# Integer products in pairs, dequantizing one tile later, and three products left for the tail

## The chip, the cores and the metric

The kernel runs on one core of a Trainium2 chip. The metric is the device time of one execution in microseconds; the time of a kernel is the median of its runs. A profile is one more execution, recorded instruction by instruction; its span runs from the first to the last instruction of the program.

## The reference, cut to what matters

```python
def reference(x, cond_8, W_base, b_base, As, Bs, rhs):      # x (16, 512, 512), rhs (512, 512)
    y = einsum('btc,oc->bto', x, W_base) + b_base
    h = einsum('btc,erc->bter', x, As)                       # 8 experts of rank 16
    y = y + 2.0 * einsum('bter,eor,be->bto', h, Bs, cond_8)
    y_scale = max(absmax(y, axis=2), 1e-12) / 127            # one scale per token
    r_scale = max(absmax(rhs, axis=0), 1e-12) / 127          # one scale per output column
    q_y, q_r = round(y / y_scale), round(rhs / r_scale)      # clipped to int8
    return x + int32(q_y @ q_r) * y_scale * r_scale
```

## The kernel before, in words

The experts are folded into one weight matrix per batch (16 batches b); each batch has 512 tokens, cut into NT = 4 tiles of 128. There are 64 tiles, numbered j = 4b + t; the batch parity s picks one of two buffers. All engines run the same list of passes, one pass per tile, written out for two batches (n = 4s + t from 0 to 7) and looped by `pairs` (L134): the first pair of batches and the last one stand outside the loop, with their own conditions (`first`, `last`).

In the pass of tile j the engines do this, each in its own order:

- **PE (TensorE)**: `fold` (L246, three matmuls at L250 to L252) makes chunk t of the next batch's weights in w_ps; `product` (L262, twelve matmuls at L277, L280, L283) multiplies the token tile with the weights in float32r, high and low halves apart, into y_ps[t % 2]; `int8_product` (L299, four bf16 matmuls at L303) multiplies the integers of tile j - 3 (LAG = 3) with those of the second weight matrix, f_q, into z_ps[t % 2]. It waits for the transposed integers (q_t_in) and for the dequantizing of the tile two before (z_set).
- **DVE (VectorE)**: `weights` (L496) adds the base weights to the fold, `dequantize` (L518, the instruction at L523) scales z_ps of tile j - 4 into z, `weights_lo` (L500, at L502) makes the low half of the weights; `rows` (L505) adds the bias (L508), takes the absolute maximum of each token (L510), and makes the scale and its reciprocal. Once in four passes it gates A for the batch after the next (`gate_a`, L479).
- **ACT (ScalarE)**: `quantize` (L403) of tile j - 1, `weights_hi` (L386), `integers` (L408, to bf16) of tile j - 1, and `tokens_hi` (L398), the high half of the next batch's tokens.
- **POOL (GpSimd)**: `tokens_lo` (L616, at L618) and once in four passes `gated_a_lo` (L611, at L613); `add_residual` (L621, at L627) adds x to tile j - 4 and writes out_sb.
- **SP (SyncE)**, the queue of all DMAs: `transpose_q` (L186) of tile j - 1; in the pass of t = 0 the load of a batch of transposed tokens (xt), the store of the second half of an older batch, and the load of x_res for the residual of this batch; in the pass of t = 2 a store of a first half. Each DMA stands behind waits on SP, in order.

y_max, y_scale and y_inv have a column for each of four tiles.

**The head.** The first pair's passes 0 to 2 also quantize the second weight matrix; f_q is written half by ACT (L431) and half by DVE (L581), from z_ps[0] and z_ps[1], and PE waits for both halves (f_q_set) ahead of the first integer product, in pass 3 (L356). Fold 8, in pass 4, waits for the low half of the gated A of batch 2 (a_lo_set, L345). DVE and POOL make xt_hi and xt_lo of batch 1 here (L589, L618).

**The tail.** The integers of tiles 62 and 63 aren't transposed by DMA: PE transposes them (`last_transposes`, L290) and ACT takes them to q_t (L415). Behind the product of tile 63 PE does, in the kernel before: the transposes of tile 62, the integer products 60, 61, 62 (the last into w_ps[0], L366), the transposes of tile 63, and product 63 in two halves (L373, into w_ps[1] and y_ps[0]). DVE dequantizes 60, 61 and 62; POOL adds the residual of these; the two halves of tile 63 are dequantized (L602) and added (L605) by DVE, each followed by its store. DVE's L602 waits until POOL has added tile 61, since it writes the same half of z.

Of the kernel before, what the change touches and what calls it, by code (L numbers as in the profile page):

```python
# [4 lines left out]
P = 128  # L5


def adaln_ffn_kernel(nc, x, x_t, cond, w_base_t, bias, lora_a, lora_b, ffn_w_t, out):
# [15 lines left out]
    PAIRS = B // 2  # L24
    TILES = B * NT
    PT = 2 * NT
    LAG = 3
    LORA_SCALE = 32.0 / 16
# [9 lines left out]
    with ctx:  # L38
        def sb(name, shape, dt=fp32):
            return ctx.enter_context(nc.sbuf_tensor(name, shape, dt))  # L40
# [41 lines left out]

        y_max = sb("y_max", [P, NT])
        y_scale = sb("y_scale", [P, NT])
        y_inv = sb("y_inv", [P, NT])
# [60 lines left out]
        def _(sp):  # L146
            def load_xt(b, s):
                sp.dma_start(xt[:, s], x_t[bass.ds(b, 1)].rearrange("b (p k) t -> (b p) k t", k=KC)
                             ).then_inc(xt_in[s], 16)
# [41 lines left out]
            def pair(i, first, last):  # L191
                for s in range(2):
                    b = 2 * i + s
                    for t in range(NT):
                        j = NT * b + t
                        n = NT * s + t
                        if not (first and n == 0 or last and n == PT - 1):
                            transpose_q(j - 1, (t - 1) % NT)
                        if t == 0:
                            if not last:  # L200

                                wait(sp, xt_hi_set, NT * b + NT)
                                wait(sp, xt_lo_set, NT * b + NT)
                                if first and s == 0:
                                    sp.wait_ge(y_mm, 1)
# [16 lines left out]
            last_rows = out[B - 1].rearrange("(p t) n -> p t n", t=NT)  # L222
            for t in range(NT - 1):
                sp.wait_ge(out_set, TILES - NT + t + 1)
                sp.dma_start(last_rows[:, t], out_sb[:, 1, t]).then_inc(last_stored[t], 16)
            for h in range(2):
                cols = slice(h * N // 2, (h + 1) * N // 2)
                sp.wait_ge(last_out_set, h + 1)
                sp.dma_start(last_rows[:, NT - 1, cols], out_sb[:, 1, NT - 1, cols]
                             ).then_inc(last_stored[NT - 1 + h], 16)  # L230

# [7 lines left out]
        def _(pe):  # L239
# [125 lines left out]
            for k in range(KO):  # L365
                mm = nc.tensor.matmul(w_ps[0][:], q_t[:, 2, k], f_q[:, k], start=(k == 0), stop=(k == KO - 1))  # L366
            mm.then_inc(z_mm, 1)
            last_transposes(1, NT - 1)

            pe.wait_ge(last_q_t_set, 2)  # L370
            for h in range(2):
                for k in range(KO):
                    mm = nc.tensor.matmul((w_ps[1] if h == 0 else y_ps[0])[:, 0:N // 2], q_t[:, NT - 1, k],  # L373
                                          f_q[:, k, h * N // 2:(h + 1) * N // 2],
                                          start=(k == 0), stop=(k == KO - 1))
                mm.then_inc(z_mm, 1)


        @block.scalar
        def _(act):  # L380
# [21 lines left out]

            def quantize(j, t):  # L403
                wait(act, y_inv_set, j + 1)
                nc.scalar.activation(q[:, t % 2], y_ps[t % 2][:], ACT.Copy, bias=MAGIC + Q_OFF,  # L405
                                     scale=y_inv[:, t:t + 1]).then_inc(q_set, 1)

# [39 lines left out]
            def pair(i, first, last):  # L447
                for s in range(2):
                    b = 2 * i + s
                    for t in range(NT):  # L450
# [4 lines left out]
                        if not (first and n <= 1):  # L455
                            quantize(j - 1, (t - 1) % NT)
                        if not (last and s == 1):
# [14 lines left out]
            take_last_transposed(0, NT - 2)  # L472
            quantize(TILES - 1, NT - 1)
            take_last_transposed(1, NT - 1)
# [3 lines left out]
        def _(dve):  # L478
# [25 lines left out]

            def rows(j, t):  # L505

                wait(dve, y_mm, j + 1)
                nc.vector.tensor_tensor(y_ps[t % 2][:], y_ps[t % 2][:], bias_all[:], ALU.add).then_inc(y_set, 1)  # L508
                wait(dve, y_set, j + 1)
                nc.vector.tensor_reduce(y_max[:, t:t + 1], y_ps[t % 2][:], AX.X, ALU.max,  # L510
                                        apply_absolute_value=True).then_inc(y_max_set, 1)
                wait(dve, y_max_set, j + 1)
                nc.vector.tensor_scalar(y_scale[:, t:t + 1], y_max[:, t:t + 1], TINY, 1.0 / INT8_MAX,
                                        ALU.max, ALU.mult).then_inc(y_scale_set, 1)
                wait(dve, y_scale_set, j + 1)
                nc.vector.reciprocal(y_inv[:, t:t + 1], y_scale[:, t:t + 1]).then_inc(y_inv_set, 1)  # L516

            def dequantize(j, t, ps=None):  # L518
# [4 lines left out]
                nc.vector.scalar_tensor_tensor(z[:, t % 2], (ps or z_ps[t % 2])[:], y_scale[:, t:t + 1], f_scale[:],  # L523
                                               ALU.mult, ALU.mult).then_inc(z_set, 1)
# [27 lines left out]
            def pair(i, first, last):  # L552
                for s in range(2):
                    b = 2 * i + s
                    for t in range(NT):
# [22 lines left out]
                        rows(j, t)  # L578
                        if first and n == 2:
# [16 lines left out]
            dve.wait_ge(x_in[1], 16 * PAIRS)  # L596
            dve.wait_ge(stored[3], 16 * (PAIRS - 1))
            t = NT - 1
            for h in range(2):
                cols = slice(h * N // 2, (h + 1) * N // 2)  # L600
                dve.wait_ge(z_mm, TILES + h)
                nc.vector.scalar_tensor_tensor(z[:, t % 2, cols], (w_ps[1] if h == 0 else y_ps[0])[:, 0:N // 2], y_scale[:, t:t + 1],  # L602
                                               f_scale[:, cols], ALU.mult, ALU.mult).then_inc(z_set, 1)
                dve.wait_ge(z_set, TILES + h)
                nc.vector.tensor_tensor(out_sb[:, 1, t, cols], z[:, t % 2, cols], x_res[:, 1, t, cols], ALU.add  # L605
                                        ).then_inc(last_out_set, 1)
# [3 lines left out]
        def _(pool):  # L610
# [9 lines left out]

            def add_residual(j, i, s, t):  # L621
# [5 lines left out]
                nc.gpsimd.tensor_tensor(out_sb[:, s, t], z[:, t % 2], x_res[:, s, t], ALU.add).then_inc(out_set, 1)  # L627

# [40 lines left out]
            for t in range(NT - 1):  # L669
                add_residual(TILES - NT + t, PAIRS - 1, 1, t)  # L670

# [33 lines left out]
```

## Time and profile before

| | before |
|---|---|
| runs shown | 299.84, 301.54, 301.85 us; median 301.54 |
| the profiled execution | 301.27 us, of which its span is 299.5 |
| PE matmul busy | 286.8 us (96% of the span), 1224 instructions |
| DVE busy | 250.1 us (83%) |
| ACT busy | 156.8 us (52%) |
| POOL busy | 182.0 us (61%) |
| DMA | 61.47 MB, mean 205 GB/s |
| granted clock of TensorE | 0.995 on the mean |

A busy share is the part of the span in which an engine has an instruction running; matmuls overlap, so their busy time is no sum of their durations. What decides is the chain that ended last, and for each stretch the wait that ends last there.

### The profile page before, as it was taken

To read this page: it belongs to the slowest core of one execution; us is meant where nothing else is said; L and a number is where in the kernel's file an instruction comes from. 1 tells how busy PE (TensorE), PEld (TensorE's weight loads), DVE (VectorE), ACT (ScalarE), POOL (GpSimd) and SP (SyncE) were. 2 spreads that over 40 slices of the span, in tenths; PEclk is the share of its full clock that TensorE was granted. 3 is DMA by queue.
4 is the path that set the end of the run, shared out by engine and by line. 5 is a ranking of instruction groups with operands and counts; after the bars stand their busy time and mean duration, and the time that the engine had idled before them with its cause. 6 is when DMAs were issued, how large, how long until landed. Compare 5 with 4: busy or idle time off the path is not lost.

```text
span 299.5 us, 4425 instructions
## 1 busy us (share of the span) xinstructions
PE 286.8 (96%) x1224; PEld 202.6 (68%) x1246; DVE 250.1 (83%) x479; ACT 156.8 (52%) x274; POOL 182.0 (61%) x150
## 2 busy tenths in 40 slices
PE   6989899999999999999999999999999999999991
PEld 2367577777777777777777777777777777777760
DVE  1798899888888888888889888888979888888664
ACT  3438565556546554654655465456546545654330
POOL 2425468665765767576566757656685665656334
PEclk9999999999999999999999999999999999999997
DMA  6995153694929579392957949295874939473683
GB/s 174 347 417 166 38 175 105 181 307 95 350 71 315 158 216 274 92 354 67 336 132 213 277 114 358 44 336 128 256 234 123 350 61 334 115 245 105 205 200 140
DMA packets 47081, 61.47 MB, mean 205 GB/s; under 512 B 35168, under 2 KB 37472, under 8 KB 43104
## 3 DMA queue, kind: packets, MB, share of 16 engines
q1 hardware_dynamic: 47072, 61.36, 68.4%
q8 instruction: 4, 0.07, 0.1%
q14 instruction: 5, 0.04, 0.0%
HBM read 36.45 MB, written 16.78 MB: 178 GB/s over the span
## 4 chain that ended last, share of the span: by engine, by line
PE 88%; DVE 7%; issue 1%; DMA 1%; POOL 1%; ACT 1%; SPq 0%; POOLq 0%; DVEq 0%
PE y_ps L280 19%; PE y_ps L277 19%; PE y_ps L283 18%; PE z_ps L303 17%; PE w_ps L252 4%; PE w_ps L251 4%; PE w_ps L250 4%; PE w_ps L243 2%; DMA b_raw<-lora_b_dram 1%; DVE y_max L510 1%; DVE y_ps L508 1%; POOL out_sb L627 1%; DVE w_lo L493 1%; DVE w_lo L502 1%; DVE f_max L529 1%
## 5 line engine op out<-in xcount | busy, mean ns | idle before, releaser
L618 POOL TENSOR_TENSOR xt_lo<-xt,xt_hi 128x512 fp32r<-128x512 f32 x60 | 76.8, 1282 | 88.7 <-ACT xt_hi L401 84.6
L405 ACT ACTIVATE q<-y_ps,y_inv 128x512 f32<-128x512 f32 x64 | 44.1, 688 | 118.3 <-DVE y_inv L516 118.3
L277 PE MATMUL y_ps<-w_hi,xt_hi 128*128 128x512 f32 x252 | 99.8, 396 | 0.0
L280 PE MATMUL y_ps<-w_lo,xt_hi 128*128 128x512 f32 x252 | 99.3, 394 | 0.0
L283 PE MATMUL y_ps<-w_hi,xt_lo 128*128 128x512 f32 x252 | 98.0, 389 | 0.0
L627 POOL TENSOR_TENSOR out_sb<-z,x_res 128x512 f32<-128x512 f32 x63 | 81.5, 1294 | 9.7 <-DVE z L523 9.7
L508 DVE TENSOR_TENSOR y_ps<-y_ps,bias_all 128x512 f32<-128x512 f32 x64 | 44.7, 698 | 28.0 <-PE y_ps L283 28.0
L303 PE MATMUL z_ps<-f_q,q_t 128*128 128x512 bf16 x226 | 59.1, 381 | 2.7 <-DVE f_q L581 1.3
L277 PEld LDWEIGHTS y_ps<-w_hi,xt_hi 128*128 128x128 f32 x252 | 47.3, 188 | 11.8
L283 PEld LDWEIGHTS y_ps<-w_hi,xt_lo 128*128 128x128 f32 x252 | 47.3, 188 | 10.8
L280 PEld LDWEIGHTS y_ps<-w_lo,xt_hi 128*128 128x128 f32 x252 | 47.3, 188 | 10.5
L510 DVE TENSOR_REDUCE y_max<-y_ps 128x1 f32<-128x512 f32 x64 | 44.3, 692 | 2.2
L523 DVE SCALAR_TENSOR_TENSOR z<-z_ps,y_scale,f_scale 128x512 f32<-128x512 f32 x62 | 46.0, 743 | 0.0
L498 DVE TENSOR_TENSOR w_ps<-w_ps,w_base 128x512 f32<-128x512 f32 x60 | 41.8, 697 | 1.3 <-issue 1.2
L502 DVE TENSOR_TENSOR w_lo<-w_ps,w_hi 128x512 fp32r<-128x512 f32 x60 | 41.4, 689 | 1.5 <-ACT w_hi L390 1.3
L303 PEld LDWEIGHTS z_ps<-f_q,q_t 128*128 128x128 bf16 x248 | 19.4, 98 | 31.8 <-issue 15.2
L412 ACT ACTIVATE q_int<-q 128x512 bf16<-128x512 f32 x62 | 39.2, 633 | 0.1
L390 ACT CAST w_hi<-w_ps 128x512 fp32r<-128x512 f32 x60 | 35.2, 587 | 5.1 <-DVE w_ps L498 5.0
L250 PE MATMUL w_ps<-b_hi,a_hi 128*128 128x512 f32 x60 | 34.9, 582 | 1.2 <-DVE w_lo L493 0.7
L401 ACT CAST xt_hi<-xt 128x512 fp32r<-128x512 f32 x56 | 34.2, 610 | 0.0
L252 PE MATMUL w_ps<-b_hi,a_lo 128*128 128x512 f32 x60 | 23.9, 399 | 0.0
L251 PE MATMUL w_ps<-b_lo,a_hi 128*128 128x512 f32 x60 | 23.6, 394 | 0.0
(56 smaller groups left out, 153.0 us busy)
## 6 DMA issues: line engine op xcount, KB each, us to landing
x_res<-x_in_dram SPq DMA_DIRECT2D x16, 1024.0 KB, 9.3
xt<-x_t_dram SPq DMA_DIRECT2D x15, 1024.0 KB, 6.3
out_dram<-out_sb SPq DMA_DIRECT2D x30, 512.0 KB, 4.3
w_base<-w_base_t_dram SPq DMA_DIRECT2D x4, 256.0 KB, 5.2
xt<-x_t_dram SPq DMA_DIRECT2D x4, 256.0 KB, 6.3
f_raw<-ffn_w_t_dram SPq DMA_DIRECT2D x4, 256.0 KB, 6.8
q_t<-q_int SPq DMA_TRANSPOSE x62, 2.4
out_dram<-out_sb SPq DMA_DIRECT2D x3, 256.0 KB, 2.5
```

The lines of the kernel that those rows point to most:

```text
L250: nc.tensor.matmul(ps[:], a_chunk(a_hi, s, k), b_hi[:], start=True, stop=False)
L277: nc.tensor.matmul(ps[:], hi, w_hi[:, s, k], start=(k == 0), stop=False)
L280: nc.tensor.matmul(ps[:], hi, w_lo[:, s, k], start=False, stop=False)
L283: mm = nc.tensor.matmul(ps[:], lo, w_hi[:, s, k], start=False, stop=(k == KC - 1))
L303: mm = nc.tensor.matmul(z_ps[t % 2][:], q_t[:, t, k], f_q[:, k], start=(k == 0), stop=(k == KO - 1))
L405: nc.scalar.activation(q[:, t % 2], y_ps[t % 2][:], ACT.Copy, bias=MAGIC + Q_OFF, scale=y_inv[:, t:t + 1]).then_inc(q_set, 1)
L502: nc.vector.tensor_tensor(w_lo[:, s, k], w_ps[k % 2][:], w_hi[:, s, k].bitcast(fp32), ALU.subtract).then_inc(w_lo_set, 1)
L508: nc.vector.tensor_tensor(y_ps[t % 2][:], y_ps[t % 2][:], bias_all[:], ALU.add).then_inc(y_set, 1)
L510: nc.vector.tensor_reduce(y_max[:, t:t + 1], y_ps[t % 2][:], AX.X, ALU.max, apply_absolute_value=True).then_inc(y_max_set, 1)
L523: nc.vector.scalar_tensor_tensor(z[:, t % 2], (ps or z_ps[t % 2])[:], y_scale[:, t:t + 1], f_scale[:], ALU.mult, ALU.mult).then_inc(z_set, 1)
L618: nc.gpsimd.tensor_tensor(xt_lo[:, s, k], xt[:, s, k], xt_hi[:, s, k].bitcast(fp32), ALU.subtract).then_inc(xt_lo_set, 1)
L627: nc.gpsimd.tensor_tensor(out_sb[:, s, t], z[:, t % 2], x_res[:, s, t], ALU.add).then_inc(out_set, 1)
```

## The change

`LAG` is 4. In every pass with an even t, PE does two integer products in a row, of tiles j - 4 and j - 3; in passes with an odd t it does none. Pass 62 does only product 58, so products 59, 60 and 61 are done behind the last token product. DVE dequantizes, and POOL adds, tile j - 5 instead of j - 4. y_max, y_scale and y_inv get eight columns. SP issues the stores, and the load of x_res, one tile later (t = 1 and t = 3); the load of xt stays at t = 0. In the tail product 61 goes to w_ps[0], 62 to w_ps[1], the halves of 63 to y_ps[0] and t_ps[0]; tiles 61 and 62 are dequantized into a new buffer, z_last, and the residual of tile 62 is added by DVE instead of POOL.

```diff
-    LAG = 3
+    LAG = 4
...
+        z_last = sb("z_last", [P, 2, N])
...
-                        if t == 0:
-                            if not last:
-
-                                wait(sp, xt_hi_set, NT * b + NT)
...
-                                load_xt(b + 2, s)
-                            if not first:
-
-                                wait(sp, out_set, NT * b - NT)
-                                store(b - 2, s, 1)
-                                load_x(b, s)
-                        if t == 2 and not (first and s == 0):
+                        if t == 0 and not last:
+
+                            wait(sp, xt_hi_set, NT * b + NT)
...
+                            load_xt(b + 2, s)
+                        if t == 1 and not first:
+
+                            wait(sp, out_set, NT * b - NT)
+                            store(b - 2, s, 1)
+                            load_x(b, s)
+                        if t == 3 and not (first and s == 0):
...
-                        if not (first and n < LAG):
-                            int8_product(j - LAG, b if t == LAG else b - 1, (t - LAG) % NT)
+                        if t % 2 == 0 and not (first and n < LAG):
+                            int8_product(j - LAG, b - 1, t)
+                            if not (last and n == PT - 2):
+                                int8_product(j - LAG + 1, b - 1, t + 1)
 
             pairs(pe, pair)
-            int8_product(TILES - 3, B - 1, 1)
-
-            pe.wait_ge(last_q_t_set, 1)
...
-            last_transposes(1, NT - 1)
...
+            int8_product(TILES - 5, B - 2, NT - 1)
+            int8_product(TILES - 4, B - 1, 0)
+
+            def last_int8_product(t, ps, cols=slice(0, N)):
...
+            pe.wait_ge(q_t_in[1], 16 * B)
+            last_int8_product(1, w_ps[0])
+            last_transposes(1, NT - 1)
+            pe.wait_ge(last_q_t_set, 1)
+            last_int8_product(2, w_ps[1])
+
+            pe.wait_ge(last_q_t_set, 2)
+            last_int8_product(3, y_ps[0], slice(0, N // 2))
+            last_int8_product(3, t_ps[0], slice(N // 2, N))
...
-                        if not first or n >= NT:
-                            dequantize(j - NT, t)
+                        if not first or n > LAG:
+                            dequantize(j - LAG - 1, (n - LAG - 1) % PT)
...
             pairs(dve, pair)
-            for j in range(TILES - 4, TILES - 1):
-                dequantize(j, j % NT, w_ps[0] if j == TILES - 2 else None)
-
-            dve.wait_ge(out_set, TILES - 2)
...
+            dequantize(TILES - 5, 3)
+            dequantize(TILES - 4, 4)
+            last_dequantize(z_last[:, 0], w_ps[0], 1, TILES - 2)
...
+            last_dequantize(z_last[:, 1], w_ps[1], 2, TILES - 1)
+            dve.wait_ge(z_set, TILES - 1)
+            nc.vector.tensor_tensor(out_sb[:, 1, 2], z_last[:, 1], x_res[:, 1, 2], ALU.add).then_inc(last_out_set, 1)
+            dve.wait_ge(out_set, TILES - 4)
             for h in range(2):
...
-                        if not first or n >= NT:
-                            add_residual(j - NT, i if s else i - 1, 1 - s, t)
+                        if not first or n > LAG:
+                            d = (n - LAG - 1) % PT
+                            add_residual(j - LAG - 1, i if n > LAG else i - 1, d // NT, d % NT)
 
             pairs(pool, pair)
-            for t in range(NT - 1):
-                add_residual(TILES - NT + t, PAIRS - 1, 1, t)
+            add_residual(TILES - 5, PAIRS - 1, 0, 3)
+            add_residual(TILES - 4, PAIRS - 1, 1, 0)
+            add_residual(TILES - 3, PAIRS - 1, 1, 1, z_last[:, 0])
```

## Rows read from the trace of the kernel before

**Rows 1.** The page's chain that ended last, share of the span by engine.

```profile
PE 88%; DVE 7%; issue 1%; DMA 1%; POOL 1%; ACT 1%; SPq 0%; POOLq 0%; DVEq 0%
```

**Rows 2.** PE's waits: us in total, times, longest us.

```profile
PE z_ps L303 <- DVE f_q L581: 1.3, 1, 1.3
...
PE w_ps L373 <- ACT q_t L419: 0.7, 1, 0.7
```

**Rows 3.** PE timeline of a pass in the middle: start us, us, instruction.

```profile
101.93 0.39 PE L251 MATMUL w_ps<-b_lo,a_hi 128*128 128x512 f32 x1
...
104.93 0.39 PE L283 MATMUL y_ps<-w_hi,xt_lo 128*128 128x512 f32 x1
...
106.27 0.39 PE L251 MATMUL w_ps<-b_lo,a_hi 128*128 128x512 f32 x1
```

**Rows 4.** PE timeline of the tail: integer products in a row.

```profile
289.24 1.89 PE L303 MATMUL z_ps<-f_q,q_t 128*128 128x512 bf16 x8
290.97 1.03 PE L366 MATMUL w_ps<-f_q,q_t 128*128 128x512 bf16 x4
```

**Rows 5.** DVE timeline of a pass in the middle (the bracket: idle before it).

```profile
101.02 0.70 DVE L508 TENSOR_TENSOR y_ps<-y_ps,bias_all 128x512 f32<-128x512 f32 x1 [0.55 <-PE y_ps L283]
...
103.39 0.74 DVE L523 SCALAR_TENSOR_TENSOR z<-z_ps,y_scale,f_scale 128x512 f32<-128x512 f32 x1
...
105.36 0.70 DVE L508 TENSOR_TENSOR y_ps<-y_ps,bias_all 128x512 f32<-128x512 f32 x1 [0.53 <-PE y_ps L283]
```

**Rows 6.** Timelines of PE, POOL and DVE in the head.

```profile
29.93 0.39 PE L283 MATMUL y_ps<-w_hi,xt_lo 128*128 128x512 f32 x1
...
36.83 0.39 PE L251 MATMUL w_ps<-b_lo,a_hi 128*128 128x512 f32 x1
...
29.43 1.28 POOL L613 TENSOR_TENSOR a_lo<-a_gated,a_hi 128x512 fp32r<-128x512 f32 x1
31.74 2.66 POOL L618 TENSOR_TENSOR xt_lo<-xt,xt_hi 128x512 fp32r<-128x512 f32 x2 [1.03 <-DVE xt_hi L589]
...
43.78 0.74 DVE L523 SCALAR_TENSOR_TENSOR z<-z_ps,y_scale,f_scale 128x512 f32<-128x512 f32 x1
```

**Rows 7.** Timelines of DVE and POOL in the tail.

```profile
289.20 0.70 DVE L508 TENSOR_TENSOR y_ps<-y_ps,bias_all 128x512 f32<-128x512 f32 x1 [1.17 <-PE y_ps L283]
...
290.93 1.41 DVE L523 SCALAR_TENSOR_TENSOR z<-z_ps,y_scale,f_scale 128x512 f32<-128x512 f32 x2
...
294.37 0.48 DVE L602 SCALAR_TENSOR_TENSOR z<-w_ps,y_scale,f_scale 128x256 f32<-128x256 f32 x1 [0.41 <-POOL out_sb L627]
294.89 0.95 DVE L605 TENSOR_TENSOR out_sb<-z,x_res 128x256 f32<-128x256 f32 x1
...
296.27 0.43 DVE L605 TENSOR_TENSOR out_sb<-z,x_res 128x256 f32<-128x256 f32 x1
...
291.85 3.71 POOL L627 TENSOR_TENSOR out_sb<-z,x_res 128x512 f32<-128x512 f32 x3 [2.45 <-DVE z L523]
```

**Rows 8.** DMA issues (KB each, us to landing; all, then near 279.7, 262.8, 281.5) and timelines.

```profile
x_res<-x_in_dram SPq DMA_DIRECT2D x16, 1024.0 KB, 9.3
...
x_res<-x_in_dram SPq DMA_DIRECT2D x1, 1024.0 KB, 7.3
...
x_res<-x_in_dram SPq DMA_DIRECT2D x1, 1024.0 KB, 5.9
...
q_t<-q_int SPq DMA_TRANSPOSE x1, 6.2
...
277.84 1.19 SPq L189 DMA_TRANSPOSE q_t<-q_int  x1
...
279.70 0.43 SPq L152 DMA_DIRECT2D x_res<-x_in_dram  x1
281.49 4.99 SPq L189 DMA_TRANSPOSE q_t<-q_int  x2
...
278.26 0.70 DVE L508 TENSOR_TENSOR y_ps<-y_ps,bias_all 128x512 f32<-128x512 f32 x1 [1.17 <-PE y_ps L283]
```

More of the change, by code:

```diff
@@ L198, in pair @@
                             transpose_q(j - 1, (t - 1) % NT)
-                        if t == 0:
-                            if not last:
-                                wait(sp, xt_hi_set, NT * b + NT)
-                                wait(sp, xt_lo_set, NT * b + NT)
-                                if first and s == 0:
-                                    sp.wait_ge(y_mm, 1)
-                                load_xt(b + 2, s)
-                            if not first:
-                                wait(sp, out_set, NT * b - NT)
-                                store(b - 2, s, 1)
-                                load_x(b, s)
-                        if t == 2 and not (first and s == 0):
+                        if t == 0 and not last:
+                            wait(sp, xt_hi_set, NT * b + NT)
+                            wait(sp, xt_lo_set, NT * b + NT)
+                            if first and s == 0:
+                                sp.wait_ge(y_mm, 1)
+                            load_xt(b + 2, s)
[4 more added lines that the diff above has]
+                        if t == 3 and not (first and s == 0):
                             wait(sp, out_set, NT * b - NT // 2)
@@ L357, in pair @@
                             pe.wait_ge(f_q_set, 2)
-                        if not (first and n < LAG):
-                            int8_product(j - LAG, b if t == LAG else b - 1, (t - LAG) % NT)
+                        if t % 2 == 0 and not (first and n < LAG):
+                            int8_product(j - LAG, b - 1, t)
+                            if not (last and n == PT - 2):
+                                int8_product(j - LAG + 1, b - 1, t + 1)
             pairs(pe, pair)
-            int8_product(TILES - 3, B - 1, 1)
-            pe.wait_ge(last_q_t_set, 1)
-            for k in range(KO):
-                mm = nc.tensor.matmul(w_ps[0][:], q_t[:, 2, k], f_q[:, k], start=(k == 0), stop=(k == KO - 1))
-            mm.then_inc(z_mm, 1)
-            last_transposes(1, NT - 1)
-            pe.wait_ge(last_q_t_set, 2)
-            for h in range(2):
+            int8_product(TILES - 5, B - 2, NT - 1)
+            int8_product(TILES - 4, B - 1, 0)
+            def last_int8_product(t, ps, cols=slice(0, N)):
                 for k in range(KO):
-                    mm = nc.tensor.matmul((w_ps[1] if h == 0 else y_ps[0])[:, 0:N // 2], q_t[:, NT - 1, k],
-                                          f_q[:, k, h * N // 2:(h + 1) * N // 2],
+                    mm = nc.tensor.matmul(ps[:, 0:cols.stop - cols.start], q_t[:, t, k], f_q[:, k, cols],
                                           start=(k == 0), stop=(k == KO - 1))
                 mm.then_inc(z_mm, 1)
+            pe.wait_ge(q_t_in[1], 16 * B)
[6 more added lines that the diff above has]
+            last_int8_product(3, t_ps[0], slice(N // 2, N))
         @block.scalar
@@ L472, in _ @@
             take_last_transposed(0, NT - 2)
-            quantize(TILES - 1, NT - 1)
+            quantize(TILES - 1, PT - 1)
             take_last_transposed(1, NT - 1)
@@ L503, in weights_lo, with rows, dequantize @@
                                         ALU.subtract).then_inc(w_lo_set, 1)
-            def rows(j, t):
+            def rows(j, n):
+                y = y_ps[n % 2]
                 wait(dve, y_mm, j + 1)
-                nc.vector.tensor_tensor(y_ps[t % 2][:], y_ps[t % 2][:], bias_all[:], ALU.add).then_inc(y_set, 1)
+                nc.vector.tensor_tensor(y[:], y[:], bias_all[:], ALU.add).then_inc(y_set, 1)
                 wait(dve, y_set, j + 1)
-                nc.vector.tensor_reduce(y_max[:, t:t + 1], y_ps[t % 2][:], AX.X, ALU.max,
+                nc.vector.tensor_reduce(y_max[:, n:n + 1], y[:], AX.X, ALU.max,
                                         apply_absolute_value=True).then_inc(y_max_set, 1)
                 wait(dve, y_max_set, j + 1)
-                nc.vector.tensor_scalar(y_scale[:, t:t + 1], y_max[:, t:t + 1], TINY, 1.0 / INT8_MAX,
+                nc.vector.tensor_scalar(y_scale[:, n:n + 1], y_max[:, n:n + 1], TINY, 1.0 / INT8_MAX,
                                         ALU.max, ALU.mult).then_inc(y_scale_set, 1)
                 wait(dve, y_scale_set, j + 1)
-                nc.vector.reciprocal(y_inv[:, t:t + 1], y_scale[:, t:t + 1]).then_inc(y_inv_set, 1)
-            def dequantize(j, t, ps=None):
+                nc.vector.reciprocal(y_inv[:, n:n + 1], y_scale[:, n:n + 1]).then_inc(y_inv_set, 1)
+            def dequantize(j, n):
                 if isinstance(j, int) and j == 0:
@@ L522, in dequantize @@
                 wait(dve, out_set, j - 1)
-                nc.vector.scalar_tensor_tensor(z[:, t % 2], (ps or z_ps[t % 2])[:], y_scale[:, t:t + 1], f_scale[:],
+                nc.vector.scalar_tensor_tensor(z[:, n % 2], z_ps[n % 2][:], y_scale[:, n:n + 1], f_scale[:],
                                                ALU.mult, ALU.mult).then_inc(z_set, 1)
@@ L577, in pair @@
                             weights_lo(j + NT, 1 - s, t)
-                        rows(j, t)
+                        rows(j, n)
                         if first and n == 2:
@@ L626, in add_residual @@
                 wait(pool, z_set, j + 1)
-                nc.gpsimd.tensor_tensor(out_sb[:, s, t], z[:, t % 2], x_res[:, s, t], ALU.add).then_inc(out_set, 1)
+                nc.gpsimd.tensor_tensor(out_sb[:, s, t], z[:, t % 2] if z_from is None else z_from, x_res[:, s, t],
+                                        ALU.add).then_inc(out_set, 1)
             nc.gpsimd.memset(ones[:], 1.0).then_inc(ones_set, 1)
```

37 lines of the change are left out of this document (21 added, 16 removed).

## The prediction

> **What bounds the kernel now.** I read the chain of waits first, then PE's waits, then the timelines of the three stretches that the change touches. In the chain PE holds 88% of the span [rows 1]: the reader sees that whatever saves time has to shorten PE's stream or the ends before and after it. PE's waits then show that between head and tail it waits for nothing; two of its waits matter here, 1.3 us for f_q ahead of the first integer product and 0.7 us for q_t ahead of the last one [rows 2]. The PE timeline of one steady pass shows the stream itself: from one L251 to the next 106.27 - 101.93 = 4.34 us [rows 3], with 15 wide matmuls (3 of the fold, 12 of the product) and 4 bf16 ones (the integer product). The tail is different: behind the last product VectorE, POOL and the output DMAs hold the chain.
>
> I work against the profiled execution: 301.27 us, span 299.5 and 1.77 around it. The median of the runs, 301.54, is 0.27 above it; I add the change to the median. The runs shown spread over 2 us, so a difference under 1% (3.0 us) can't be told from none.
>
> **Part by part.**
>
> *Two integer products in a row.* The number of matmuls stays. What goes is the change between wide and bf16 work. From L251 at 101.93 to the last L283 at 104.93 are 13 steps: 0.231 us each [rows 3]. Eight bf16 matmuls in a row take 290.97 - 289.24 = 1.73, so 0.216 each and 0.865 for a product [rows 4]. A pass by these is 15 x 0.231 + 0.865 = 4.33; measured are 4.34. The switch into bf16 and back thus costs 0.013 us; the 10 ns steps of the records leave it between 0 and 0.03. Before, products 0 to 59 each stand between wide matmuls (60 groups); after, 29 pairs and one single do (30). Removed: 30 x 0.013 = 0.4 us (0 to 0.9), all on PE's stream, so on the path.
>
> *Cover in the steady passes.* PE's stretches now alternate: from the end of an even tile's product to the odd one's 8 x 0.216 + 15 x 0.231 = 5.2 us, from the odd one's to the next even one's 3.47. VectorE needs 105.36 - 101.02 - 0.53 idle = 3.81 a pass [rows 5], so it is 0.35 late for each even tile, and makes that good in the long stretch. Who waits: the second product of a pair writes the z_ps that the dequantizing of an odd tile must have read in the same pass. Counted from the odd tile's bias add, that dequantize ends at 103.39 + 0.74 - 101.02 = 3.11, and the second product starts at 3.47 - 0.2 (bias adds start that long after PE's stream has passed on: 105.36 against 105.16) + 0.87 = 4.14. That leaves 1.0 us: cost nothing. Transposes: the due time of an odd tile's product is three tiles on as before, an even one's four. The store and x_res load that SP issues one tile later stay one tile behind adds that are one tile later too; nothing behind them in SP's queue is due sooner.
>
> *The head.* LAG 4 takes away the wait for f_q. Next late is the low half of the gated A: PE's third product streams out at 29.93 + 0.23 = 30.16, the POOL subtraction for fold 8 ends at 29.43 + 1.28 = 30.71 [rows 6]. Then 3 x 0.231 of fold, and product 4 reaches its last matmul at 30.76 + 0.69 + 11 x 0.231 = 33.99, but its xt_lo comes at 31.74 + 2.66 = 34.40. So it ends near 34.68, two integer products run to 36.41, and the second matmul of the next fold starts at 36.64, where it stood at 36.83: 0.19 saved, not 1.3. Then a new wait: VectorE is still behind here. Its second dequantize in pass 6 keeps its place at 43.78 + 0.74 = 44.52 [rows 6], while PE wants to start integer product 3 at 36.41 + 2 x 3.47 + 0.87 = 44.22. Stall 0.35 with the semaphore. Head: +0.2 us (-0.5, if VectorE catches up in time and POOL is earlier; +0.6, if it is later than the rows say). From pass 8 on I find no wait.
>
> *The tail.* Product 59 moves behind the last token product, which therefore ends 0.87 earlier. Let zero be its bias add (L508, before at 289.20) [rows 7]. Before, products 60, 61 and 62 filled the time until the last quantizing; after, 59, 60, 61 do, with the same length, and 62 goes into the 0.7 us in which PE waited for q_t. So the last product is done at the same distance from zero. VectorE: dequantize 59 at +1.73 (as L523 at 290.93), 60 to +3.14, 61 to +3.8, 62 behind its product at +3.9 to +4.65. Then comes an add that POOL did before, 512 wide, on VectorE. POOL meanwhile adds 59, 60, 61 at 3.71/3 = 1.24 each from +2.65, to +3.9, +5.1, +6.35: three adds as before, but 0.8 later than the three that started at 291.85. The 256-wide add took 0.95 beside POOL's last add, which ended at 291.85 + 3.71 = 295.56, 0.28 before it; free, it took 0.43 [rows 7]. So VectorE's add waits for POOL. If it goes in between POOL's second and third, it ends at +5.7, POOL ends at +6.9, the half-wide steps (0.48 + 0.43 each, the first add again behind POOL) at +8.0. If it waits for the third, it ends at +6.9 and the halves at +8.6. Before, the end stood at 296.27 + 0.43 - 289.20 = +7.5. The tail from zero is longer by 0.5 in the one case (0.3 without a bunching of the last stores) and by 1.1 in the other, less 0.2 as halves no longer wait for POOL: 0.3 to 0.9. I take 0.6, for no row shows VectorE between two POOL adds that follow without a gap.
>
> The Trainium skill ("SBUF — State Buffer", section "Who interferes with whom") says that a VectorE instruction with two SBUF inputs and a GpSimd one that reads SBUF exclude each other for the whole instruction, and that the order of issue decides. By that rule VectorE's add, issued before POOL's third, goes in between, and the sum would be 0.1 lower; the trace agrees on the blocking (0.95 against 0.43) and shows nothing on the order.
>
> *Sum:* -0.4 (switches) + 0.2 (head) - 0.87 (product 59) + 0.6 (tail) = -0.47. Ends: -0.9 - 0.5 - 0.87 + 0.3 = -2.0 and 0 + 0.6 - 0.87 + 0.9 = +0.6.
>
> **The rivals.**
>
> *The last x_res load stands in front of tile 61.* SP issues it one tile later, behind the transpose of tile 60. That transpose is issued 281.49 - 278.26 = 3.23 after the tile's bias add, the load 279.70 - 277.84 = 1.86 after a transpose [rows 8]. Tile 60's bias add is at zero - (3 x 2.77 + 3 x 0.865) = -10.9, so the load goes out at -5.8. A transpose behind it landed 281.49 + 6.2 - 279.70 - 7.3 = 0.7 after it, and product 61 is due at +1.77: it decides when the load takes over 6.9 us. The rows have 5.9, 7.3 and, as the median of all, 9.3 [rows 8]. With 7.3 PE is 0.4 late, which the tail's POOL chain swallows; with 9.3 it is 2.4 late, the two last products and dequantizes with it, and the end comes 1.4 later than forecast: +0.9 on before, 302.4. Against it: 9.3 was seen where an xt load went ahead, and the last pair has none.
>
> *VectorE falls behind in every pair.* If the margin of 1.0 us is used up, PE waits once a pair at the second product. Each 0.15 us over costs 29 x 0.15 = 4.4 us: 305.5. For it: the 0.35. Against it: 1.1 us of idle time a pair.
>
> *The switch costs a weight load.* If a load of 0.1 us is exposed at each change, 30 go: -3.0 and 298.5. Against it: the 4.33 of 4.34 above.
>
> *Nothing is gained.* The tail gives back all that product 59 brought, and the switches are free: 301.5.
>
> **How the numbers follow.** Forecast 0.55: 301.54 - 0.47 = 301.1 us. Load in front of tile 61: 0.20. Nothing: 0.14. Weight load: 0.06. VectorE behind: 0.05. The first three lie within 1%; of the fourth most is over 1% faster (0.05), of the fifth most over 1% slower (0.04): within 1% is 0.91. The likeliest case with its bounds spans 299.5 to 302.1; with the load in front of tile 61 at 302.4 I give 299.3 to 302.5.
>
> **What would show it.** Right: a pair of passes of 8.67 us instead of 8.68; no PE wait for f_q, one of some 0.6 for a_lo and one of some 0.35 for z in pass 6; the last token product about 1 us earlier; VectorE's 512-wide add in the tail at over 1 us. Wrong: PE waits in the loop, a pair under 8.6, or PE waiting for tile 61's q_t in the tail.

## The result, and the profile after

The changed kernel takes 298.74 us (median of 22 runs, 297.97 to 300.52); the kernel before, run beside it, 299.94 (22 runs, 299.23 to 301.86). The ratio is 0.9949 with an interval of 0.9932 to 0.9966: 0.51% faster, some 1.5 us (1.0 to 2.0); the medians alone are 1.2 apart. The class within 1% was right, and so was the sign, but the gain is three times the forecast 0.47 us, and 298.74 lies under the range. A second reason for that is the base: the forecast was added to 301.54, the median of three runs, and over 22 runs the kernel before takes 1.6 us less. The profiled execution took 300.10 us, against 301.27 before. What the budget below leaves out is the start, which moves from profile to profile: the bias add of tile 0 stood between 14.4 and 17.5 us in the profiles of this study, so stages are compared from one bias add to another.

The page after, its span, PE and the chain by engine (for [rows 1]):

```profile
span 298.4 us, 4447 instructions
PE 286.1 (96%) x1230; PEld 204.5 (69%) x1246; DVE 250.6 (84%) x480; ACT 158.3 (53%) x274; POOL 180.8 (61%) x149
PE 76%; DVE 15%; issue 3%; DMA 3%; ACT 1%; DVEq 0%; SPq 0%
```

PE's share of the chain fell from 88% to 76% though PE works as before. The reason is in PE's waits, after (for [rows 2]):

```profile
PE w_ps L251 <- issue: 0.5, 1, 0.5
PE z_ps L304 <- DVE z L530: 0.2, 1, 0.2
...
PE w_ps L370 <- DMA q_t<-q_int: 0.2, 1, 0.2
```

The wait for f_q is gone, and the last product's wait for q_t from ACT too. One wait of 0.2 us for z has come, and through it the chain is followed back along VectorE for the whole head. A share of the chain says through which engine the end is traced, not what the engine costs.

The bias adds, one for each tile: the row of the line over the whole span, after and then before (first and last start):

```profile
L515 DVE TENSOR_TENSOR y_ps<-y_ps,bias_all x64: 682/691/700, 17.5 to 287.2; 128x512 f32<-128x512 f32 x64
```

```profile
L508 DVE TENSOR_TENSOR y_ps<-y_ps,bias_all x64: 681/699/700, 17.0 to 289.2; 128x512 f32<-128x512 f32 x64
```

From the first to the last are 269.7 us after and 272.2 before: 2.5 less. From the last to the end of the span are 298.4 - 287.2 = 11.2 after, 10.3 before: 0.9 more. So the loop gave more than forecast, and the tail took back more. Finer, with tiles 9 and 60 as marks: DVE timeline after, then before:

```profile
58.29 0.70 DVE L515 TENSOR_TENSOR y_ps<-y_ps,bias_all 128x512 f32<-128x512 f32 x1 [0.39 <-PE y_ps L284]
...
276.35 0.70 DVE L515 TENSOR_TENSOR y_ps<-y_ps,bias_all 128x512 f32<-128x512 f32 x1 [0.24 <-PE y_ps L284]
```

```profile
57.62 0.70 DVE L508 TENSOR_TENSOR y_ps<-y_ps,bias_all 128x512 f32<-128x512 f32 x1 [0.25 <-PE y_ps L283]
```

Tile 60 stood at 278.26 before [rows 8].

| stretch, us | before | after | difference | forecast |
|---|---|---|---|---|
| tile 0 to tile 9 (head) | 40.7 | 40.8 | +0.2 | +0.2 |
| tile 9 to tile 60 | 220.64 | 218.06 | -2.58 | -0.87 (product 59) and most of -0.4 |
| tile 60 to tile 63 | 10.9 | 10.9 | -0.1 | the rest |
| last bias add to the end | 10.3 | 11.2 | +0.9 | +0.6 |

Up to tile 60 PE does one integer product fewer than before. Without its 0.87 the middle is shorter by 1.71, over the 25 pairs that lie in it: 0.068 each. The cadence of PE shows the same. One fold matmul of every pass, 49 passes in a row (its line from the first start to the last), after and before (for [rows 3]):

```profile
L252 PE MATMUL w_ps<-b_lo,a_hi x49: 394/394/396, 63.5 to 270.2; 128*128 128x512 f32 x49
```

```profile
L251 PE MATMUL w_ps<-b_lo,a_hi x49: 394/394/394, 62.9 to 271.2; 128*128 128x512 f32 x49
```

After: 206.7/24 = 8.613 us a pair. Before: 208.3/48 = 4.340 a pass, 8.679 a pair. The difference is 0.067 a pair, where the forecast had 0.013.

Where these 0.067 sit: PE timeline of one pair, after (two integer products end ahead of the first line):

```profile
106.57 0.39 PE L252 MATMUL w_ps<-b_lo,a_hi 128*128 128x512 f32 x1
...
107.73 0.39 PE L278 MATMUL y_ps<-w_hi,xt_hi 128*128 128x512 f32 x1
...
109.77 0.40 PE L251 MATMUL w_ps<-b_hi,a_hi 128*128 128x512 f32 x1
...
110.94 0.39 PE L284 MATMUL y_ps<-w_hi,xt_lo 128*128 128x512 f32 x1
```

The wide matmuls don't keep one spacing. From 106.57 to 107.73 are 5 steps of 0.232; from there to 109.77 are 9 steps, 2.04/9 = 0.2267. The next pass has no bf16 group, and yet its first five steps, from 109.77 to 110.94, are 0.234 each on the mean: the fold itself starts a short slow stretch. The trace of before had this too. One more line of the pass in [rows 3]:

```profile
104.25 0.39 PE L283 MATMUL y_ps<-w_hi,xt_lo 128*128 128x512 f32 x1
```

From 101.93 to 104.25 are 10 steps of 0.232, and from 104.25 to 104.93 are 3 of 0.227. In a pass of before ten or more of the wide matmuls stand in the slow stretch behind the bf16 group. The prediction took the mean of slow and settled, 0.231, for the undisturbed spacing. Against 15 x 0.2267 = 3.400 and 0.216 for a bf16 matmul [rows 4], a pass of before is 4.340 - 3.400 - 0.864 = 0.076 too long.

### The profile page after: what moved, and what is told of

It is laid out like the page before. It is cut to its first block, busy times and chain, and to the rows that moved or that the text cites. A ratio compares the mean times of both kernels' runs of the same rounds, so it can differ in the third digit from the quotient of the medians.

```text
span 298.4 us, 4447 instructions
## 1 busy us (share of the span) xinstructions
PE 286.1 (96%) x1230; PEld 204.5 (69%) x1246; DVE 250.6 (84%) x480; ACT 158.3 (53%) x274; POOL 180.8 (61%) x149
## 4 chain that ended last, share of the span: by engine, by line
PE 76%; DVE 15%; issue 3%; DMA 3%; ACT 1%; DVEq 0%; SPq 0%
PE z_ps L304 16%; PE y_ps L281 15%; PE y_ps L284 15%; PE y_ps L278 15%; PE w_ps L251 4%; PE w_ps L253 4%; PE w_ps L252 4%; DVE y_max L517 3%; DVE y_ps L515 3%; PE w_ps L244 2%; DMA q_t<-q_int 2%; DVE z L530 2%; DMA b_raw<-lora_b_dram 2%; DVE w_ps L505 1%; DVE w_lo L509 1%
## 5 line engine op out<-in xcount | busy, mean ns | idle before, releaser
L278 PE MATMUL y_ps<-w_hi,xt_hi 128*128 128x512 f32 x252 | 98.6, 391 | 0.0
L642 POOL TENSOR_TENSOR out_sb<-z,x_res 128x512 f32<-128x512 f32 x61 | 78.5, 1288 | 8.8 <-DVE z L530 8.8
L304 PE MATMUL z_ps<-f_q,q_t 128*128 128x512 bf16 x228 | 54.6, 380 | 1.3 <-DVE z L530 0.2
L278 PEld LDWEIGHTS y_ps<-w_hi,xt_hi 128*128 128x128 f32 x252 | 47.3, 188 | 10.9 <-ACT q L412 0.2
L281 PEld LDWEIGHTS y_ps<-w_lo,xt_hi 128*128 128x128 f32 x252 | 47.3, 188 | 10.8 <-DVE w_lo L509 0.3
L530 DVE SCALAR_TENSOR_TENSOR z<-z_ps,y_scale,f_scale 128x512 f32<-128x512 f32 x61 | 45.2, 743 | 0.0
L304 PEld LDWEIGHTS z_ps<-f_q,q_t 128*128 128x128 bf16 x244 | 21.4, 98 | 29.7 <-DVE z L530 5.0
L251 PE MATMUL w_ps<-b_hi,a_hi 128*128 128x512 f32 x60 | 29.9, 498 | 1.7 <-DVE w_lo L500 0.7
```

What stands on the lines that cost most here:

```text
L278: nc.tensor.matmul(ps[:], hi, w_hi[:, s, k], start=(k == 0), stop=False)
L281: nc.tensor.matmul(ps[:], hi, w_lo[:, s, k], start=False, stop=False)
L304: mm = nc.tensor.matmul(z_ps[t % 2][:], q_t[:, t, k], f_q[:, k], start=(k == 0), stop=(k == KO - 1))
L530: nc.vector.scalar_tensor_tensor(z[:, n % 2], z_ps[n % 2][:], y_scale[:, n:n + 1], f_scale[:], ALU.mult, ALU.mult).then_inc(z_set, 1)
L642: nc.gpsimd.tensor_tensor(out_sb[:, s, t], z[:, t % 2] if z_from is None else z_from, x_res[:, s, t], ALU.add).then_inc(out_set, 1)
```

## The experiments

**The change's parts.** Pairing undone, with the rest as changed: one integer product in each pass, of tile j - 4.

```diff
-if t % 2 == 0 and not (first and n < LAG):
+if not (first and n < LAG) and not (last and n == PT - 1):
     int8_product(j - LAG, b - 1, t)
-    if not (last and n == PT - 2):
-        int8_product(j - LAG + 1, b - 1, t + 1)
```

> The changed kernel with the pairing alone undone: one integer product in every pass, four tiles behind, the tail as changed. Theory A (the wide matmuls themselves run slower behind each switch to bf16 and back, so a pair of passes costs 0.067 us more with single products): the steady pass is 4.34 us again, and the kernel is 29 x 0.067 = 1.9 us slower than the changed one, less the 0.25 us stall in the head that single products don't have: about 1.7 slower, near the kernel before plus 0.2. Theory B (the forecast's: 0.013 us a switch, and the rest of the gain lies in head and tail): only 0.1 to 0.2 us slower than the changed kernel, still 1.3 faster than before.

Measured: 300.46 us, ratio to before 1.0011 (0.9987 to 1.0035). PE's fold line:

```profile
L252 PE MATMUL w_ps<-b_lo,a_hi x49: 394/394/394, 61.9 to 270.2; 128*128 128x512 f32 x49
```

208.3/48 = 4.340 a pass, the pass of before. Without the pairing no gain is left: the longer lag and the new tail alone bring nothing. Between this kernel and the changed one the ratios differ by 0.62%, some 1.9 us, as large as all pairs together, 29 x 0.067 = 1.9. The two profiles put 1.7 between the first and the last bias add (the pairs, less the stall in the head) and 0.5 behind it, where the tail is 11.7 us instead of 11.2; why is seen below.

Product 59 back in the loop:

```diff
-if not (last and n == PT - 2):
-    int8_product(j - LAG + 1, b - 1, t + 1)
+int8_product(j - LAG + 1, b - 1, t + 1)
...
-int8_product(TILES - 5, B - 2, NT - 1)
```

> Product 59 back in the pass of tile 62, beside product 58; two integer products instead of three are left for the tail. Theory (forecast): the last token product comes 0.87 us later and the end stands as far behind it as in the changed kernel, so 0.9 us slower; less, down to 0.3, if tile 61's transposed integers are no longer waited for and the VectorE add of tile 62 gets in ahead of POOL's third add. Rival (what is left for the tail doesn't matter): no difference from the changed kernel.

Measured: 299.80 us, ratio 0.9992 (0.9973 to 1.001). Keeping product 59 for the tail is thus worth 0.43%, 1.3 us, and without it too nearly all of the gain is gone. In the profile the stretch from tile 9 to the last bias add is 0.84 longer, the product's 0.865, and the tail 0.5: VectorE's add did get in ahead of POOL's third here, but the tail is 11.7, longer and not shorter as the expectation had it.

SP's order as before (the stores and the load of x_res at t = 0 and t = 2):

```diff
-if t == 1 and not first:
+if t == 0 and not first:
...
-if t == 3 and not (first and s == 0):
+if t == 2 and not (first and s == 0):
```

> The changed kernel with SP's stores and x_res load issued in the passes of the kernel before (t = 0 and t = 2). Theory (SP's order is worth little): within 0.2 us of the changed kernel; x_res loads take some 9 us to land again instead of 6.5. Rival 1 (the load in front of tile 61 costs time in the tail): 0.2 to 0.7 us faster, PE no longer waiting for tile 61's transposed integers. Rival 2 (SP now waits for adds that come a tile later, with a transpose behind it): slower, with PE waits for transposed integers in the loop.

Measured: 298.72 us, ratio 0.9953 (0.9934 to 0.9972), the changed kernel's own. The wait of 0.2 us for tile 61's integers is gone from PE's waits here, and nothing is gained. The first rival's wait exists, at 0.2 us where the prediction's rival had 2.4, and no time came of it.

**The tail.** Tile 62 and the halves of tile 63 dequantized in place in PSUM, so that VectorE's adds have one operand in SBUF:

```diff
-last_dequantize(z_last[:, 1], w_ps[1], 2, TILES - 1)
+last_dequantize(w_ps[1][:], w_ps[1], 2, TILES - 1)
...
-nc.vector.tensor_tensor(out_sb[:, 1, 2], z_last[:, 1], x_res[:, 1, 2], ALU.add)...
+nc.vector.tensor_tensor(out_sb[:, 1, 2], w_ps[1][:], x_res[:, 1, 2], ALU.add)...
```

> The changed kernel, but the last two tiles are dequantized in place in PSUM, so that VectorE's adds read one operand from PSUM and one from SBUF. Theory (the 1.67 us add of tile 62 is 0.7 us of work behind a POOL add on a shared port): that add takes 0.7 us, the last add ends about 1.0 us earlier and the kernel is 0.7 us faster than the changed one, the stores taking the rest. Rival (the last stores set the end): 0 to 0.2 us faster.

Measured: 298.86 us, ratio 0.996 (0.9939 to 0.9981): no faster than the changed kernel. The timelines show why. The tail after: DVE, POOL, SP (for [rows 7]), and the DMA engines' busy tenths in 40 slices of 291 to 298 us:

```profile
288.93 1.41 DVE L530 SCALAR_TENSOR_TENSOR z<-z_ps,y_scale,f_scale 128x512 f32<-128x512 f32 x2
...
292.35 1.67 DVE L614 TENSOR_TENSOR out_sb<-z_last,x_res 128x512 f32<-128x512 f32 x1
...
295.31 0.42 DVE L620 TENSOR_TENSOR out_sb<-z,x_res 128x256 f32<-128x256 f32 x1
...
289.76 2.50 POOL L642 TENSOR_TENSOR out_sb<-z,x_res 128x512 f32<-128x512 f32 x2 [2.35 <-DVE z L530]
292.22 1.26 POOL L642 TENSOR_TENSOR out_sb<-z_last,x_res 128x512 f32<-128x512 f32 x1
...
291.05 0.33 SPq L159 DMA_DIRECT2D out_dram<-out_sb  x1
292.28 1.55 SPq L225 DMA_DIRECT2D out_dram<-out_sb  x2
...
DMA  0000099999997999400799999989975189300000
```

With the adds in PSUM (bias add of tile 63 at 285.99):

```profile
290.80 0.69 DVE L614 TENSOR_TENSOR out_sb<-w_ps,x_res 128x512 f32<-128x512 f32 x1
...
292.79 0.42 DVE L620 TENSOR_TENSOR out_sb<-t_ps,x_res 128x256 f32<-128x256 f32 x1
...
291.01 1.25 POOL L642 TENSOR_TENSOR out_sb<-z_last,x_res 128x512 f32<-128x512 f32 x1
```

VectorE's add takes 0.69 instead of 1.67 and POOL's is untouched. VectorE ends 292.79 + 0.42 - 285.99 = 7.2 us after the last bias add, against 295.31 + 0.42 - 287.20 = 8.5; the span ends 11.2 after it in both. So shortening VectorE's chain, by which the prediction reckoned the tail, moves the end by nothing. The stores hold it: from 291.9 us to 296 the DMA engines are at nine tenths with one hole of two slices (0.35 us) at 294. The half batch that SP issued at 291.05 (512 KB) and tiles 60 to 63 (1 MB) stand in one queue. Tile 61's store waits for POOL's third add, which ends at 293.48, 6.3 after the bias add; the hole lies behind that, ahead of its bytes. From the end of this add to the end of the span are 4.9 us in both kernels (298.4 - 293.48 and 297.2 - 292.26). From VectorE's last add they are 2.7 in the changed kernel, much as before (299.5 - 296.70 = 2.8), and 4.0 with the adds in PSUM. In the changed kernel the two limits thus end almost together.

With SP's order as before (bias add at 285.20; DMA slices of 289 to 299 us):

```profile
290.00 0.80 DVE L614 TENSOR_TENSOR out_sb<-z_last,x_res 128x512 f32<-128x512 f32 x1
...
292.64 0.42 DVE L620 TENSOR_TENSOR out_sb<-z,x_res 128x256 f32<-128x256 f32 x1
...
290.22 1.71 POOL L642 TENSOR_TENSOR out_sb<-z_last,x_res 128x512 f32<-128x512 f32 x1
...
DMA  0005989989950007999989996300000000000000
```

Here PE had no 0.2 us to wait for, VectorE's add began before POOL's, and POOL's took 1.71 instead of 1.26. The writing has a hole of three slices (0.75 us), and the tail in this profile is 11.7 instead of 11.2. Whichever of the two begins first makes the other late, and POOL's add is the one that a store waits for. VectorE ends 7.9 after the bias add, sooner than the changed kernel's 8.5; the span, 296.9, ends 3.8 behind that and 5.0 behind POOL's third add. The profiles with single products and with product 59 in the loop show the same: VectorE first, a tail of 11.7, the end 3.8 behind VectorE and 4.9 to 5.0 behind POOL. These are single profiles: the whole times (298.74, 298.72 and 298.86 for the changed kernel, SP's order and the adds in PSUM) don't tell a tail of 11.2 from one of 11.7.

So tile 61's add moved from POOL to VectorE, ahead of tile 62's, from PSUM like the other adds of the tail; SP stores tile 61 first, then 60, with its order in the loop as before:

```diff
+nc.vector.tensor_tensor(out_sb[:, 1, 1], w_ps[0][:], x_res[:, 1, 1], ALU.add)...
...
-add_residual(TILES - 3, PAIRS - 1, 1, 1, z_last[:, 0])
...
+sp.dma_start(last_rows[:, 1], out_sb[:, 1, 1])...
+sp.wait_ge(out_set, TILES - NT + 1)
+sp.dma_start(last_rows[:, 0], out_sb[:, 1, 0])...
```

> The changed kernel with SP's order of before, the last three tiles dequantized in place in PSUM, and the residual of tile 61 added by VectorE too, its store ahead of tile 60's; POOL adds only tiles 59 and 60 in the tail. Theory (the end is set by the 768 KB of the last stores, which queue from the store of tile 61 on, 4.4 us to the end): that store goes out at 4.7 us behind the last token tile's bias add instead of 6.3 to 6.75, VectorE's last add ends near 7.9, and the tail is 10.3 to 10.5 us instead of 11.2 to 11.7: 0.7 us faster than the changed kernel. Rival (VectorE's chain sets the end): no faster, as that chain ends no sooner than in the third experiment.

(The third experiment in this text is the one with the adds in PSUM.) Measured: 297.87 us against 300.14, ratio 0.9927 (0.9906 to 0.9949). This is the lowest of the study, but its interval overlaps the changed kernel's, so a gain on it is not shown by the whole times. Tail (bias add at 285.00; DMA slices of 285.1 to 296 us):

```profile
288.94 0.69 DVE L613 TENSOR_TENSOR out_sb<-w_ps,x_res 128x512 f32<-128x512 f32 x1
...
290.33 0.69 DVE L616 TENSOR_TENSOR out_sb<-w_ps,x_res 128x512 f32<-128x512 f32 x1
...
292.31 0.42 DVE L622 TENSOR_TENSOR out_sb<-t_ps,x_res 128x256 f32<-128x256 f32 x1
...
287.56 2.49 POOL L644 TENSOR_TENSOR out_sb<-z,x_res 128x512 f32<-128x512 f32 x2 [2.36 <-DVE z L530]
...
DMA  9600000000000000299999999999999985200000
```

No hole is left in the writing, and the tail is 295.8 - 285.0 = 10.8, where 10.3 to 10.5 was expected. VectorE's last add ends 7.7 after the bias add, 0.5 later than with the adds in PSUM and POOL's third add kept, and yet the tail is 0.4 shorter: the rival, VectorE's chain, does not hold the end in this profile. The tail is still longer than the 10.3 of before, where a half batch of 512 KB had been written before the last tiles came.

**The switch.** Two readings were open: a fixed price for each change between bf16 and wide work, or one that depends on the length of the group. Four kernels tell them apart; each ran once, and only its cadence is used. The first does half of each integer product in the loop (so its output lacks that half): a group of 4 in every second pass.

```diff
-for k in range(KO):
+for k in range(KO // 2):
```

> The changed kernel with half of every integer product left out inside the pairs of passes (two of its four chunks of the contraction; the tail keeps all four): a pair then has one group of 4 bf16 matmuls instead of 8, in every second pass. Compared is the steady pair on PE, by its records. Theory P (a price for each group, whatever its length): the pair costs what the changed kernel's does, less 4 x 0.216: 8.613 - 0.863 = 7.75 us. Theory L (behind a longer group the wide matmuls settle sooner): the group costs what a single one does before, so 0.02 us more: 7.77. PE should not wait for VectorE, which needs some 7.5 us a pair when it runs without a break.

The second has single products, each done twice over: a group of 8 in every pass.

```diff
-for k in range(KO):
+for k in [*range(KO), *range(KO)]:
```

> The single products of the first experiment with each integer product computed twice over (the second time from the start again, so that the result is the same): 8 bf16 matmuls in every pass. Theory P (a price for each group): the pass is 4.340 + 0.863 = 5.203 us. Theory L (length matters): as the pass of the changed kernel that follows a group of 8, 3.430 + 8 x 0.216 + 0.014 = 5.17 to 5.18 us.

The last two have single products with two more matmuls (6 in every pass) and with each done three times (12).

```diff
+for k in range(2):
+    nc.tensor.matmul(z_ps[t % 2][:], q_t[:, t, k], f_q[:, k], start=(k == 0), stop=(k == 1))
```

> The single products of the first experiment with the first two chunks computed once more ahead of each (result the same): 6 bf16 matmuls in every pass. With the slow stretch of a group of 4 the pass would be 4.340 + 2 x 0.216 = 4.772 us, with that of a group of 8 it would be 4.749. If the wide matmuls settle the sooner the longer the group, it lies between.

```diff
-for k in range(KO):
+for k in [*range(KO), *range(KO), *range(KO)]:
```

> The single products of the first experiment with each computed three times over (result the same): 12 bf16 matmuls in every pass. With the slow stretch of a group of 8 the pass is 5.180 + 0.863 = 6.043 us; if a longer group helps further, less, at the least 6.02 (the slow stretch that a fold has behind wide matmuls).

PE's fold line in each, in this order:

```profile
L252 PE MATMUL w_ps<-b_lo,a_hi x49: 394/394/396, 60.9 to 247.4; 128*128 128x512 f32 x49
```

```profile
L252 PE MATMUL w_ps<-b_lo,a_hi x49: 394/394/394, 67.4 to 316.1; 128*128 128x512 f32 x49
```

```profile
L252 PE MATMUL w_ps<-b_lo,a_hi x49: 393/393/393, 64.1 to 292.3; 128*128 128x512 f32 x49
```

```profile
L252 PE MATMUL w_ps<-b_lo,a_hi x50: 394/394/394, 67.2 to 364.4; 128*128 128x512 f32 x50
```

What a pass takes beyond 3.400 us and 0.216 for each bf16 matmul (good to some 0.005, by the tenths of these lines; an error in 3.400 or 0.216 would shift or tilt the whole column):

| bf16 group of a pass | pass, us | beyond |
|---|---|---|
| 4 (before, singles) | 208.3/48 = 4.340 | 0.076 |
| 6 | 228.2/48 = 4.754 | 0.058 |
| 8 | 248.7/48 = 5.181 | 0.053 |
| 12 | 297.2/49 = 6.065 | 0.073 |
| 8 and none (the changed kernel, a pair) | 8.613 | 0.085 |
| 4 and none (halves, a pair) | 186.5/24 = 7.771 | 0.107 |

A pass with no group is 0.085 - 0.053 = 0.032 too long, and by the halves 0.107 - 0.076 = 0.031: the two agree. So the 0.067 a pair is 2 x 0.076 - 0.085, of which 0.076 - 0.032 = 0.044 comes from the pass that no longer has a group, and 0.076 - 0.053 = 0.023 from a group of 8 that disturbs less than one of 4. A fixed price falls: groups of 4 in pairs, of 8 and of 6 came as expected if a longer group disturbs less. But the price does not fall steadily with the length either: 12 cost as much as 4, and that expectation (6.04 us or less) failed. PE timeline of a pass with 12, behind its group:

```profile
152.11 0.39 PE L252 MATMUL w_ps<-b_lo,a_hi 128*128 128x512 f32 x1
...
154.43 0.39 PE L284 MATMUL y_ps<-w_hi,xt_lo 128*128 128x512 f32 x1
...
155.11 0.39 PE L284 MATMUL y_ps<-w_hi,xt_lo 128*128 128x512 f32 x1
```

These are ten steps of 0.232 and three of 0.227, the pattern behind a group of 4. Counted from the fold's second matmul, on the mean of the steady passes of each trace, the slow stretch is ten steps behind 4 and 12, some eight behind 6, five behind 8, and five in a pass without a group.

One kernel kept the columns of a pair and changed the number of instructions, with each product's last matmul split into two of 256 columns:

```diff
-for k in range(KO):
-    mm = nc.tensor.matmul(z_ps[t % 2][:], q_t[:, t, k], f_q[:, k], ...)
+for k in range(KO - 1):
+    nc.tensor.matmul(z_ps[t % 2][:], q_t[:, t, k], f_q[:, k], ...)
+for h in range(2):
+    cols = slice(h * N // 2, (h + 1) * N // 2)
+    mm = nc.tensor.matmul(z_ps[t % 2][:, cols], q_t[:, t, KO - 1], f_q[:, KO - 1, cols], ...)
```

> The changed kernel with the last bf16 matmul of every integer product in the loop cut into two of 256 columns: groups of 10 bf16 matmuls with the columns of 8. If only the length in columns counts, the steady pair stays at 8.613 us, plus 0.005 to 0.01 for two more starts. If how weight loads and matmuls stand to one another at the end of the group counts, the pattern of the wide matmuls behind it changes, by some 0.02 us a pair either way.

```profile
L252 PE MATMUL w_ps<-b_lo,a_hi x49: 396/405/405, 61.0 to 268.2; 128*128 128x512 f32 x49
```

207.2/24 = 8.633 a pair, 0.020 more than the changed kernel. Some 0.012 of it lies in the 13 steps behind the group (2.9885 us on the mean of 20 pairs, 2.9765 in the changed kernel), so the pattern behind the group did change, and not only by the two more starts. What the slow stretch behind a group depends on stays open: neither the number of bf16 matmuls nor their columns order these cases. Nothing was tried on the wide matmuls themselves.

## Why the prediction was right or wrong

- *The switches: the step that failed.* "The switch into bf16 and back thus costs 0.013 us" came out as -0.4 and measured -1.7 over 25 pairs, -1.9 over all. The mechanism, fewer changes between the two kinds of work, was right, as the kernel with the pairing undone shows; the term was sized at a quarter. The working subtracted 15 x 0.231 from a pass, and 0.231 already held the disturbance. The disturbance is spread over ten matmuls behind the switch, so that no single gap shows it, and the bound (0 to 0.9) took only the rounding of the records into account. With the settled steps of the same pass, 0.227, the 30 groups removed would have been bounded by 30 x 0.076 = 2.3 us, and the range would have reached down to 298.2 and held the result.
- *The base, a second step that failed.* The change was added to the median of three runs, 301.54. The prediction named their spread of 2 us but gave it no place in the range. Over 22 runs 16 lie between 299.2 and 300.9 and six between 301.4 and 301.9; two of the three were among the six. From 299.94 the same sum gives 299.5 and the same range 297.7 to 300.9, with the result inside. Of the 2.3 us between forecast and result 1.6 are the base and 0.7 the change.
- *The rival of an exposed weight load* named a cost of 0.1 a switch with a chance of 0.06. Its size was nearer (0.067 for each switch removed). No single gap of 0.1 stands in the rows; whether weight loads have a part in the slow stretch stays open.
- *Cover in the steady passes:* right. PE has no wait in the loop behind pass 6; VectorE does not fall behind.
- *The head:* right to 0.1 us, and by its own steps. The wait for f_q is replaced by one at fold 8 and one for z in pass 6. PE timeline after:

```profile
31.31 0.47 PE L251 MATMUL w_ps<-b_hi,a_hi 128*128 128x512 f32 x1 [0.52 <-issue]
...
45.18 1.02 PE L304 MATMUL z_ps<-f_q,q_t 128*128 128x512 bf16 x4 [0.24 <-DVE z L530]
```

The forecast had some 0.6 and 0.35. The first is put down to "issue", but it ends 0.1 us behind POOL's subtraction for fold 8:

```profile
29.94 1.27 POOL L628 TENSOR_TENSOR a_lo<-a_gated,a_hi 128x512 fp32r<-128x512 f32 x1
```

- *Product 59:* right, 0.84 by the kernel that has it back. The 0.87 in the budget of the middle stretch is taken from the forecast and does not test it.
- *The tail:* +0.9 against +0.6, at the edge of its bounds. Row by row the forecast's second case came: VectorE's add of tile 62 stood behind POOL's third, took 1.67 us and ended at +6.8 (forecast 6.9); the last add ended at +8.5 (8.6). What was missed is that the stores behind POOL's third add end as late. An add that ends 1.3 earlier moved the end by nothing, and where the first case came (VectorE first, its last add at +7.9, forecast 8.0) the tail was 1.4 longer than before, outside the bounds. (The working also calls POOL's three adds 0.8 later; its own +2.65 is 291.85 - 289.20, their place before. Nothing hangs on it.)
- *Who goes first.* The Trainium skill ("SBUF — State Buffer", section "Who interferes with whom") says that the one of the two which issues first holds the shared port and the other is blocked, and that a VectorE instruction with at most one SBUF input, outside its two-port modes, stays out of it. All three cases of the runs agree: 1.67 and 1.26 with POOL first, 0.80 and 1.71 with VectorE first, 0.69 and 1.25 with one operand in PSUM. The 0.1 that the prediction took off for VectorE going first did not come: the tail was longer.
- *The load in front of tile 61:* it went out 4.8 us ahead of the last bias add (forecast 5.8), took 6.3 us, and PE waited 0.2 us for the transpose behind it. The prediction had put that wait among its signs of being wrong; no time came of it.

The four terms with their measured sizes, -1.9 + 0.2 - 0.87 + 0.9, give -1.7; the ratio gives -1.5 (-2.0 to -1.0).

## What to carry to other kernels

Before a mean spacing goes into a sum as the undisturbed rate, split the run behind a switch into its first and its last steps; if they differ, the sum has to start from the settled ones, and the bound on what the switch costs is the whole of the difference. Where the runs of the base spread by more than the change, their spread belongs into the range. Fewer groups of another kind of matmul can pay even where PE waits for nothing; whether longer ones do has to be measured (8 did here, 12 did not). In a tail, look at what the DMA engines do until the end before counting on an engine's chain: in the profiles here only an earlier store of tile 61 shortened the tail against the changed kernel's, by 0.4 us, which the whole times don't show clear of noise.

## What the runs showed of the hardware that was not expected

- Float32r matmuls of 512 columns space at 0.2267 us when settled, and at 0.232 for a stretch behind a group of bf16 ones, while bf16 ones space at 0.216. The stretch costs 0.053 to 0.076 us a pass with a group, 0.032 in one without, and not in the order of the group's length: behind 12 it is as long as behind 4, ten steps, and behind 8 only five.
- Splitting the last 512-column bf16 matmul of each of a pair's two products into two of 256 lengthened the pair by 0.020 us, 0.012 of it in the wide matmuls behind.
- In the profile with a wait of 0.2 us on PE in the tail, POOL's add went ahead of VectorE's, and the tail was 11.2 us; in the profile with SP's order as before, without that wait, VectorE's went ahead, and it was 11.7. A small delay of the one engine stood beside a shorter end.
